# Cross-attention: subtracting the row maxima with one full product per key tile instead of a pair of products on 32 rows

## The chip, the cores and the metric

One NeuronCore of one Trainium2 chip runs the whole layer in one launch. The metric is the device time of one execution in microseconds (us); the number given for a kernel is the median of its runs.

## The reference, cut to what matters

The layer is a cross-attention, a causal self-attention and a feed-forward with low-rank adapters, each added to `x` (256 rows of 1024). The change lies in the cross-attention alone: 32 query heads in 8 groups of 4 attend to 4096 context rows and the 256 rows themselves, 4352 keys of 128 dimensions.

```python
scores = jnp.einsum('bhgqd,bhkd->bhgqk', qg, k) * scale
probs = jax.nn.softmax(scores.astype(jnp.float32), axis=-1).astype(q.dtype)
out = jnp.einsum('bhgqk,bhkd->bhgqd', probs, v)
```

A softmax is the same for any number that is subtracted from all scores of a query; the kernel subtracts an approximate maximum, so that the exponential stays in range.

## The kernel before, in words

Projections of queries, keys and values come first and leave their results in DRAM; then comes the cross-attention (function `cross_attention`), then its output projection, the self-attention and the feed-forward. Products that need float32 accuracy are split: each operand is held as a high and a low part of type float32r, and a product is three passes, high by high, high by low, low by high (`PASSES`).

The cross-attention is cut into 16 units (`UNITS`) of 2 heads by 256 queries, 512 columns together, one bank of PSUM wide. Each unit has 17 steps (`STEPS`), and a step handles a pair of key tiles of 128 keys, t = 0 and 1: 272 steps in all. Scores lie with the keys on partitions and the queries along the columns, so the maximum of a query has to be subtracted along the columns, with a row that is the same on all partitions. TensorE does that: it adds a product to the bank in which the scores accumulate.

The order of the work is written out by hand for each engine, with semaphores between them. TensorE's loop over units and steps (lines 1108 to 1122) issues in each step:

- `scores(u, s, 0)`: three products (line 1062) into one of five rotating banks, after `low_probs` of an earlier pair has freed it (`s_lo`);
- `beside(u, s, 0)`: the work of a slot, as below;
- `scores(u, s, 1)`: three products into the next bank;
- `subtract_max(u, s)` (lines 1065 to 1075): after a wait, two products with 32 rows each, on partitions 0 to 31 for the bank of t = 0 and 32 to 63 for that of t = 1; ones times `shift`, the row of negated maxima that stands alike on all 128 partitions. The second releases ScalarE (`s_s`);
- `beside(u, s, 1)`, then `weigh_values` of the pair two steps back: three products (line 1087) for each of its tiles, with `beside(u, s, 2)` between the two.

Slots (`SLOTS`, `MAX_PLACES`) are small pieces of work for the next or the last unit, laid at a place 0, 1 or 2 of a step; their products alternate between banks 6 and 7, each waiting until the one two before it was used (`s_used`). The 34 approximate maxima of the next unit (`maxima`, line 1017: queries by keys, high parts alone) take places 0 and 1 of steps 0 to 14, place 0 of step 15 and place 2 of steps 6, 8 and 10. The sum and the spread of the inverse sums of the last unit (lines 821 and 827) take place 2 of steps 2 and 4. The last slot of a unit is the shift at place 0 of step 16 (`SHIFT_AT`): `spread_shift` (line 1023), ones times the diagonals `spike` that hold the maxima, 128 by 128 by 512 columns.

VectorE reduces each product of maxima (line 1178), and after the last, at step 15, `spike_of` (lines 1181 to 1189) takes their maximum and multiplies the identity by it and by 1/32. At step 16 `take_shift` (line 1192) copies the spread from PSUM to `shift`. Its other work of a step is `low_probs` (line 1217), the low part of the exponentials. ScalarE works strictly in order: `exponential` (line 1137) waits for `s_s`, then `copy` (1150), then `high_probs` (1157). For every fifth pair the two banks are not neighbours, and each of these takes two instructions. GpSimd adds the copies up (line 1000).

Unit 0 has its maxima ahead of the loop (lines 1103 to 1106 on TensorE, 1234 to 1240 on VectorE). The last unit has no maxima of a next one; there VectorE also makes the copy (line 1231), and products of the output projection (`project`, line 182) stand between the steps. SyncE loads queries, keys and values of later units when `s_s` or `s_pv` has reached their step.

Of the kernel before, what the change touches and what calls it, by code (L numbers as in the profile page):

```python
# [30 lines left out]
P = 128  # L31
# [36 lines left out]
def over_last(ap, shape):  # L68

    return ap.unsqueeze(len(shape) - 1).broadcast_to(list(shape))  # L70
# [694 lines left out]

MAX_CHUNKS = CTX // BANK
MAX_SLOTS = ROW_TILES * UNIT_HEADS * MAX_CHUNKS + 2
SUM_AT, SPREAD_AT, SHIFT_AT = (2, 2), (4, 2), (STEPS - 1, 0)
MAX_PLACES = ([(s, place) for s in range(STEPS - 1) for place in range(3 if s in (6, 8, 10) else 2)])[:MAX_SLOTS]


def slot_numbers():

    slots = {}
    for u in range(UNITS):
        work = {}
        if u < UNITS - 1:  # L780
            work.update({at: ("max", k) for k, at in enumerate(MAX_PLACES)})
            work[SHIFT_AT] = ("shift", 0)
        if u > 0:
            work[SUM_AT] = ("sum", 0)
            work[SPREAD_AT] = ("spread", 0)
        for at in sorted(work):
            slots[(u, *at)] = (len(slots), *work[at])
    return slots
# [93 lines left out]
def cross_attention(core, shared, out, own, q_scratch, k_scratch, v_scratch, o_scratch):  # L882
# [19 lines left out]
    copies = core.sbuf("probs_copies", [P, 2, 2, BANK], stack=own)  # L902
    sums = core.sbuf("probs_sums", [P, 2, 2, BANK], stack=own)
    ones_r = core.sbuf("ones_f32r", [P, P], F32R, stack=own)
    spike = core.sbuf("minus_max_diagonal", [P, TILES, P], F32R, stack=own)
    shift = core.sbuf("minus_max_spread", [P, 2, BANK], F32R, stack=own)
    peaks = core.sbuf("chunk_max", [P, 2, TILES, MAX_CHUNKS + 1], stack=own)
    minus_max = core.sbuf("minus_max", [P, 2, TILES], stack=own)

# [2 lines left out]
    s_ones = core.sem("x_ones_f32r")  # L912
    s_first = core.sem("x_first_maxima_products")
    s_fmax = core.sem("x_first_maxima")
    s_fshift = core.sem("x_first_shift")
    s_slot = core.sem("x_slot_products")
    s_used = core.sem("x_slots_used")
    s_max = core.sem("x_max")
# [22 lines left out]
    with nc.Block() as block:  # L941
# [69 lines left out]
        @block.tensor  # L1011
        def _(eng):
            def maxima(u, k, bank):

                for c, chunk, at in max_columns(k):
                    width = at.stop - at.start
                    mm = eng.matmul(ps[:, bank, at], queries[:, u % 3, 0, c * P:(c + 1) * P],  # L1017
                                    keysT_hi[u // 2 % 2][:, chunk * BANK:chunk * BANK + width], start=True, stop=True)
                return mm

            def spread_shift(u, bank):
                eng.wait_ge(s_spike, u + 1)
                return eng.matmul(ps[:, bank, :], ones_r[:, :], spike[:, :, :].rearrange("p c n -> p (c n)"),
                                  start=True, stop=True)

            def wait_unit(u):
                eng.wait_ge(s_q[u % 3], 16 * (u // 3 + 1))
                if u % 2 == 0:
                    eng.wait_ge(s_khi[u // 2 % 2], 16 * (u // 4 + 1))

            def beside(u, s, place):

                if (u, s, place) not in SLOTS:
                    return
                number, kind, k = SLOTS[(u, s, place)]
                bank = AUX + number % 2
                wait(eng, s_used, number - 1)
                if kind == "max":
                    if k == 0:
                        wait_unit(u + 1)  # L1040
                    mm = maxima(u + 1, k, bank)
                elif kind == "shift":
                    mm = spread_shift(u + 1, bank)
                elif kind == "sum":
                    mm = outputs.sums(eng, u - 1, bank)
                else:
                    mm = outputs.spread(eng, u - 1, bank)
                mm.then_inc(s_slot, 1)

            def scores(u, s, t):  # L1050

                n = STEPS * u + s
                bank = (2 * n + t) % 5
                if n == 0:
                    eng.wait_ge(s_fmax, MAX_SLOTS)
                wait(eng, s_lo, n - 2 + t)
                wait(eng, s_lcopy, n - 2 + t - LAST_PAIR)
                if u % 2 == 0 and t == 0 and s in (0, EARLY):
                    eng.wait_ge(s_klo[s // EARLY], 16 * (u // 2 + 1))
                at = slice((2 * s + t) * P, (2 * s + t + 1) * P)  # L1060
                for i, (k, q) in enumerate(PASSES):
                    eng.matmul(ps[:, bank, :], (keysT_hi[u // 2 % 2], keysT_lo)[k][:, at], queries[:, u % 3, q, :],  # L1062
                               start=(i == 0), stop=False)

            def subtract_max(u, s):

                n = STEPS * u + s
                if u == 0:
                    eng.wait_ge(s_fshift, 1)
                else:  # L1070
                    eng.wait_ge(s_used, SLOTS[(u - 1, *SHIFT_AT)][0] + 1)
                for t in range(2):
                    at = slice(32 * t, 32 * (t + 1))
                    mm = eng.matmul(ps[:, (2 * n + t) % 5, :], ones_r[at, :], shift[at, u % 2, :], start=False, stop=True)  # L1074
                mm.then_inc(s_s, 1)

            def weigh_values(n, t):

                u, s = n // STEPS, n % STEPS
                if t == 0:  # L1080
                    eng.wait_ge(s_lo, n + 1)
                    if s == 0:
                        wait(eng, outputs.s_oc, u)
                    if u % 2 == 0 and s in (0, EARLY):
                        eng.wait_ge(s_v[s // EARLY], 16 * (u // 2 + 1))
                for i, (v, p) in enumerate(PASSES):
                    mm = eng.matmul(ps[:, O_BANK, :], values[:, v, 2 * s + t, :], probs[p][:, n % 3, t, :],  # L1087
                                    start=(s == 0 and t == 0 and i == 0), stop=(s == STEPS - 1 and t == 1 and i == 2))
                if t == 1:
                    mm.then_inc(s_pv, 1)  # L1090

            def project(t, c, g):
                if (t, c, g) == (0, 0, 0):
                    eng.wait_ge(s_used, len(SLOTS))
                if (t, c, g) == (1, 0, 0):
                    eng.wait_ge(s_lcopy, STEPS - 1)
                eng.wait_ge(out.s_o[c], 16)
                eng.wait_ge(out.s_wlo, out.HEADS * c + g + 1)
                return out.product(eng, ps, c, t, g, (c, g) == (0, 0), False)

            eng.wait_ge(s_ones, 1)
            wait_unit(0)
            for k in range(MAX_SLOTS):
                wait(eng, s_fmax, k - 4)
                maxima(0, k, k % 5).then_inc(s_first, 1)
            spread_shift(0, AUX + 1).then_inc(s_first, 1)

            for u in range(UNITS):
                for s in range(STEPS):
                    n = STEPS * u + s  # L1110
                    scores(u, s, 0)
                    beside(u, s, 0)
                    scores(u, s, 1)
                    subtract_max(u, s)
                    beside(u, s, 1)
                    if n >= 2:
                        weigh_values(n - 2, 0)
                    beside(u, s, 2)
                    if n >= 2:
                        weigh_values(n - 2, 1)  # L1120
                    if u == LAST and s in PRODUCT_AT:
                        project(0, *PRODUCT_AT[s])
            weigh_values(PAIRS - 2, 0)
            weigh_values(PAIRS - 2, 1)
            project(1, 0, 0)
            project(1, 0, 1).then_inc(out.s_mm, 1)
            project(1, 1, 0)
            weigh_values(PAIRS - 1, 0)
            weigh_values(PAIRS - 1, 1)
            project(1, 1, 1).then_inc(out.s_mm, 1)  # L1130
# [42 lines left out]
        def _(eng):  # L1173
# [7 lines left out]
            def spike_of(u):  # L1181
# [2 lines left out]
                eng.tensor_reduce(minus_max[:, u % 2, :], peaks[:, u % 2, :, :], AX.X, ALU.max,  # L1184
                                  negate=True).then_inc(s_max, 1)
                eng.wait_ge(s_max, u + 1)
                eng.scalar_tensor_tensor(out=spike[:, :, :], in0=core.ident[:, :].unsqueeze(1).broadcast_to(shape),
                                         scalar=1.0 / 32, in1=over_last(minus_max[:, u % 2, :], shape),
                                         op0=ALU.mult, op1=ALU.mult).then_inc(s_spike, 1)

            def take_shift(u, bank):
                return eng.tensor_copy(shift[:, u % 2, :], ps[:, bank, :])

            def use(u, s, place):

# [4 lines left out]
                eng.wait_ge(s_slot, number + 1)  # L1200
                if kind == "max":
                    ins = chunk_maximum(u + 1, k, bank)
                elif kind == "shift":
                    ins = take_shift(u + 1, bank)
                elif kind == "sum":
                    ins = outputs.invert(eng, bank)
                else:
# [28 lines left out]
                chunk_maximum(0, k, k % 5).then_inc(s_fmax, 1)  # L1236
            eng.wait_ge(s_fmax, MAX_SLOTS)
            spike_of(0)
            eng.wait_ge(s_first, MAX_SLOTS + 1)
            take_shift(0, AUX + 1).then_inc(s_fshift, 1)  # L1240

            for u in range(UNITS):
                for s in range(STEPS):
# [936 lines left out]
```

## Time and profile before

| | us |
|---|---|
| median of 3 runs | 2322.11 |
| lowest and highest run | 2319.25, 2327.93 |
| the profiled execution, its own time | 2323.95 |
| its span, from the first to the last instruction | 2322.1 |
| TensorE busy in the span | 2228.5 (96%) |

The profile is of one execution. The views used are the page's table of busy time, busy time by stretch, groups of instructions by line, one line's instructions, and the timeline of one engine, which merges neighbouring instructions of the same kind: the start of the first and the time from there to the end of the last. Matmuls overlap in the records, so a start less the start before it is what a matmul costs in a stream, not its duration.

### The profile page before, as it was taken

To read this page: it belongs to the slowest core of one execution; us is meant where nothing else is said; L and a number is where in the kernel's file an instruction comes from. 1 tells how busy PE (TensorE), PEld (TensorE's weight loads), DVE (VectorE), ACT (ScalarE), POOL (GpSimd) and SP (SyncE) were. 2 spreads that over 40 slices of the span, in tenths; PEclk is the share of its full clock that TensorE was granted. 3 is DMA by queue.
4 is the path that set the end of the run, shared out by engine and by line. 5 is a ranking of instruction groups with operands and counts; after the bars stand their busy time and mean duration, and the time that the engine had idled before them with its cause. 6 is when DMAs were issued, how large, how long until landed. Compare 5 with 4: busy or idle time off the path is not lost. (4 is left out here: it accounts for less than half of the span.)

```text
span 2322.1 us, 26240 instructions
## 1 busy us (share of the span) xinstructions
PE 2228.5 (96%) x10038; PEld 1704.4 (73%) x10038; DVE 1205.1 (52%) x1530; ACT 1123.0 (48%) x1419; POOL 761.8 (33%) x364
## 2 busy tenths in 40 slices
PE   7999999999999898999999999999999999888889
PEld 5888888888888775677777777777777776666567
DVE  5322222222222276666666666666666667444654
ACT  4111111111111252677777777777777776332543
POOL 0100000000000010466666666666666666400100
PEclk9999999999999998999999999999999999899899
DMA  7343443434343487013040221304021220374242
GB/s 236 94 132 106 120 124 102 132 94 135 97 128 94 142 295 282 23 42 150 10 172 19 75 107 65 127 10 173 19 99 83 80 100 1 100 270 173 77 67 91
DMA packets 207609, 258.03 MB, mean 111 GB/s; under 512 B 24576, under 2 KB 166144, under 8 KB 200352
## 3 DMA queue, kind: packets, MB, share of 16 engines
q1 hardware_dynamic: 207520, 256.85, 33.5%
q8 instruction: 56, 0.92, 0.2%
q14 instruction: 33, 0.27, 0.0%
HBM read 167.69 MB, written 89.13 MB: 111 GB/s over the span
## 5 line engine op out<-in xcount | busy, mean ns | idle before, releaser
L1000 POOL TENSOR_TENSOR probs_sums<-probs_sums,probs_copies 128x1024 f32<-128x1024 f32 x256 | 620.7, 2425 | 440.4 <-ACT probs_copies L1150 405.2
L1178 DVE TENSOR_REDUCE chunk_max<-psum 128x1 f32<-128x512 f32 (+1 forms) x544 | 370.1, 686 | 288.8 <-PE psum L1017 287.3
L1087 PE MATMUL psum<-probs_part,values 128*128 128x512 f32 x1632 | 444.4, 400 | 0.0
L1137 ACT ACTIVATE psum<-psum 128x1024 f32<-128x1024 f32 x326 | 277.6, 866 | 296.7 <-PE psum L1074 296.7
L426 PE MATMUL psum<-wk_part,key_rowsT_part 128*128 128x512 f32 x1632 | 383.4, 394 | 10.5 <-DVE wk_part L622 10.4
L426 PEld LDWEIGHTS psum<-wk_part,key_rowsT_part 128*128 128x128 f32 x1632 | 305.9, 189 | 74.3 <-issue 9.3
L1087 PEld LDWEIGHTS psum<-probs_part,values 128*128 128x128 f32 x1632 | 300.9, 188 | 72.9 <-issue 18.6
L1217 DVE TENSOR_TENSOR probs_part<-psum,probs_part 128x1024 fp32r<-128x1024 f32 x326 | 333.7, 1037 | 14.8 <-ACT probs_part L1157 14.7
L1062 PE MATMUL psum<-queries,keysT_hi 128*128 128x512 f32 x1088 | 337.8, 392 | 1.2 <-DVE probs_copies L1231 1.0
L401 POOL TENSOR_TENSOR rms_small<-rms_small,minus_half 128x8 f32<-128x8 f32 x42 | 68.8, 1637 | 817.7 <-DVE rms_small L642 817.7
L1157 ACT ACTIVATE probs_part<-psum 128x1024 fp32r<-128x1024 f32 x326 | 281.5, 885 | 0.4
L1150 ACT ACTIVATE probs_copies<-psum 128x1024 f32<-128x1024 f32 (+1 forms) x288 | 249.4, 883 | 7.7
L1017 PE MATMUL psum<-keysT_hi,queries 128*128 128x512 f32 (+1 forms) x576 | 241.8, 434 | 5.8 <-ACT ones_f32r L1160 4.2
L1062 PEld LDWEIGHTS psum<-queries,keysT_hi 128*128 128x128 f32 x1088 | 204.4, 189 | 45.5 <-issue 1.8
L1062 PE MATMUL psum<-queries,keysT_lo 128*128 128x512 f32 x544 | 212.7, 391 | 0.0
L639 DVE TENSOR_REDUCE rms_small<-squares 128x8 f32<-128x1024 f32 x42 | 51.2, 1219 | 279.6 <-ACT squares L530 279.6
L530 ACT ACTIVATE squares<-psum 128x1024 f32<-128x1024 f32 x42 | 43.1, 1027 | 312.9 <-PE psum L426 296.8
L426 PE MATMUL psum<-wv_part_last,key_rowsT_part 128*128 128x512 f32 x816 | 191.2, 390 | 2.4 <-DVE wv_part_last L622 2.4
L426 PE MATMUL psum<-wv_part_first,key_rowsT_part 128*128 128x512 f32 x816 | 191.1, 389 | 0.8 <-DVE wv_part_first L622 0.8
L426 PEld LDWEIGHTS psum<-wv_part_last,key_rowsT_part 128*128 128x128 f32 x816 | 153.0, 188 | 34.9 <-DVE wv_part_last L622 3.3
L426 PEld LDWEIGHTS psum<-wv_part_first,key_rowsT_part 128*128 128x128 f32 x816 | 153.0, 188 | 33.4 <-DVE wv_part_first L622 1.7
L1017 PEld LDWEIGHTS psum<-keysT_hi,queries 128*128 128x128 f32 x576 | 108.7, 191 | 81.8 <-DVE chunk_max L1178 59.0
(177 smaller groups left out, 1996.1 us busy)
## 6 DMA issues: line engine op xcount, KB each, us to landing
k_scratch<-q_part SPq DMA_DIRECT2D x68, 512.0 KB, 5.9
values<-v_scratch SPq DMA_DIRECT2D x8, 2304.0 KB, 8.5
v_scratch<-w_raw SPq DMA_DIRECT2D x34, 512.0 KB, 4.6
v_scratch<-v_out SPq DMA_DIRECT2D x34, 512.0 KB, 3.4
keysT_hi<-k_scratch SPq DMA_DIRECT2D x8, 2176.0 KB, 11.5
key_rows<-in_ctxT SPq DMA_DIRECT2D x32, 512.0 KB, 6.5
values<-v_scratch SPq DMA_DIRECT2D x8, 2048.0 KB, 8.4
wo_raw<-in_Wo SPq DMA_DIRECT2D x16, 1024.0 KB, 7.2
```

The costliest lines, as they stand in the source:

```text
L401: eng.tensor_tensor(small[:, 2, :], small[:, 1, :], core.minus_half[:, :], ALU.pow).then_inc(s_rms, 1)
L426: mm = eng.matmul(ps[:, bank + half, :], rowsT[s][:, par, k, :], piece(m, k)[:, half * BANK:(half + 1) * BANK], start=(k == 0 and n == 0), ...
L639: eng.tensor_reduce(small[:, 0, :], square[:, :].rearrange("p (h d) -> p h d", d=DIM), AX.X, ALU.add).then_inc(s_sum, 1)
L1000: eng.tensor_tensor(sums[:, u % 2, :, :], sums[:, u % 2, :, :], copies[:, adds(u, s) % 2, :, :], ALU.add).then_inc(s_add, 1)
L1017: mm = eng.matmul(ps[:, bank, at], queries[:, u % 3, 0, c * P:(c + 1) * P], keysT_hi[u // 2 % 2][:, chunk * BANK:chunk * BANK + width], st ...
L1062: eng.matmul(ps[:, bank, :], (keysT_hi[u // 2 % 2], keysT_lo)[k][:, at], queries[:, u % 3, q, :], start=(i == 0), stop=False)
L1087: mm = eng.matmul(ps[:, O_BANK, :], values[:, v, 2 * s + t, :], probs[p][:, n % 3, t, :], start=(s == 0 and t == 0 and i == 0), stop=(s == ...
L1137: ins = eng.activation(ps[:, banks, :], ps[:, banks, :], ACT.Exp)
L1150: ins = eng.activation(target[:, tiles, :], ps[:, banks, :], ACT.Copy)
L1157: ins = eng.activation(probs[0][:, n % 3, tiles, :], ps[:, banks, :], ACT.Copy)
L1178: return eng.tensor_reduce(peaks[:, u % 2, c:c + count, chunk], ps[:, bank, :].rearrange("p (c n) -> p c n", c=count), AX.X, ALU.max)
L1217: ins = eng.tensor_tensor(probs[1][:, n % 3, tiles, :], ps[:, banks, :], probs[0][:, n % 3, tiles, :].bitcast(F32), ALU.subtract)
```

## The change

`shift` and all that makes it are gone: the slot at step 16, `spread_shift`, `take_shift`, the semaphore of the first one and `subtract_max`. Instead `spike` has a buffer for each parity of the unit, holds the identity times the maxima without the factor 1/32, and each call of `scores` ends with a fourth product into its bank, ones times the four diagonals (128 rows by 512 columns). The wait for `spike` stands once for a unit, ahead of its first such product.

```diff
-SUM_AT, SPREAD_AT, SHIFT_AT = (2, 2), (4, 2), (STEPS - 1, 0)
+SUM_AT, SPREAD_AT = (2, 2), (4, 2)
...
-            work[SHIFT_AT] = ("shift", 0)
...
-    spike = core.sbuf("minus_max_diagonal", [P, TILES, P], F32R, stack=own)
-    shift = core.sbuf("minus_max_spread", [P, 2, BANK], F32R, stack=own)
+    spike = core.sbuf("minus_max_diagonal", [P, 2, TILES, P], F32R, stack=own)
...
-            def spread_shift(u, bank):
-                eng.wait_ge(s_spike, u + 1)
-                return eng.matmul(ps[:, bank, :], ones_r[:, :], spike[:, :, :].rearrange("p c n -> p (c n)"),
-                                  start=True, stop=True)
...
                 for i, (k, q) in enumerate(PASSES):
                     eng.matmul(ps[:, bank, :], (keysT_hi[u // 2 % 2], keysT_lo)[k][:, at], queries[:, u % 3, q, :],
                                start=(i == 0), stop=False)
-
-            def subtract_max(u, s):
-
-                n = STEPS * u + s
-                if u == 0:
-                    eng.wait_ge(s_fshift, 1)
-                else:
-                    eng.wait_ge(s_used, SLOTS[(u - 1, *SHIFT_AT)][0] + 1)
-                for t in range(2):
-                    at = slice(32 * t, 32 * (t + 1))
-                    mm = eng.matmul(ps[:, (2 * n + t) % 5, :], ones_r[at, :], shift[at, u % 2, :], start=False, stop=True)
-                mm.then_inc(s_s, 1)
+                if s == 0 and t == 0:
+                    eng.wait_ge(s_spike, u + 1)
+                mm = eng.matmul(ps[:, bank, :], ones_r[:, :], spike[:, u % 2, :, :].rearrange("p c n -> p (c n)"),
+                                start=False, stop=True)
+                if t == 1:
+                    mm.then_inc(s_s, 1)
...
-            spread_shift(0, AUX + 1).then_inc(s_first, 1)
...
-                    subtract_max(u, s)
...
-                eng.scalar_tensor_tensor(out=spike[:, :, :], in0=core.ident[:, :].unsqueeze(1).broadcast_to(shape),
-                                         scalar=1.0 / 32, in1=over_last(minus_max[:, u % 2, :], shape),
-                                         op0=ALU.mult, op1=ALU.mult).then_inc(s_spike, 1)
-
-            def take_shift(u, bank):
-                return eng.tensor_copy(shift[:, u % 2, :], ps[:, bank, :])
+                eng.tensor_tensor(spike[:, u % 2, :, :], core.ident[:, :].unsqueeze(1).broadcast_to(shape),
+                                  over_last(minus_max[:, u % 2, :], shape), ALU.mult).then_inc(s_spike, 1)
...
-            eng.wait_ge(s_first, MAX_SLOTS + 1)
-            take_shift(0, AUX + 1).then_inc(s_fshift, 1)
```

## Rows read from the trace of the kernel before

**Rows 1.** The page's busy time by engine, and the granted TensorE clock by slice
```profile
PE 2228.5 (96%) x10038; PEld 1704.4 (73%) x10038; DVE 1205.1 (52%) x1530; ACT 1123.0 (48%) x1419; POOL 761.8 (33%) x364
...
PEclk9999999999999998999999999999999999899899
```
**Rows 2.** Busy time by stretch: PE, PEld, DVE, ACT, POOL (instructions), granted clock, DMA share, GB/s
```profile
932.00:937.00 5.00, 4.46 (x11) 2.79 (x11) 1.87 (x3) 0.00 (x0) 0.00 (x0) 0.50 0.02 7
1010.00:1950.00 940.00, 940.00 (x3992) 672.82 (x3992) 634.05 (x857) 709.40 (x856) 592.31 (x266) 1.00 0.21 81
```
**Rows 3.** Groups by line, 1010 to 1950 us: count, busy, mean ns, idle before and releaser
```profile
L1137 ACT ACTIVATE psum<-psum 128x1024 f32<-128x1024 f32 (+1 forms) x286 | 242.9, 864 | 222.0 <-PE psum L1074 222.0
...
L1074 PE MATMUL psum<-minus_max_spread,ones_f32r 32*128 32x512 f32 x476 | 118.7, 495 | 0.0
...
L1074 PEld LDWEIGHTS psum<-minus_max_spread,ones_f32r 32*128 32x128 f32 x476 | 43.9, 181 | 84.2 <-issue 84.2
```
**Rows 4.** Timeline of PE, one step with maxima at places 0 and 1 (start, length)
```profile
1402.74 0.50 PE L1074 MATMUL psum<-minus_max_spread,ones_f32r 32*128 32x512 f32 x2
...
1405.34 0.39 PE L1062 MATMUL psum<-queries,keysT_lo 128*128 128x512 f32 x1
1405.57 0.39 PE L1017 MATMUL psum<-keysT_hi,queries 128*128 128x512 f32 x1
1405.80 0.62 PE L1062 MATMUL psum<-queries,keysT_hi 128*128 128x512 f32 x2
1406.25 0.39 PE L1062 MATMUL psum<-queries,keysT_lo 128*128 128x512 f32 x1
1406.57 0.50 PE L1074 MATMUL psum<-minus_max_spread,ones_f32r 32*128 32x512 f32 x2
1406.99 0.50 PE L1017 MATMUL psum<-keysT_hi,queries 128*128 128x512 f32 x1
1407.33 0.85 PE L1087 MATMUL psum<-probs_part,values 128*128 128x512 f32 x3
```
**Rows 5.** Timeline of PE, the last step of unit 14 and the first of unit 15
```profile
1934.94 0.40 PE L1062 MATMUL psum<-queries,keysT_lo 128*128 128x512 f32 x1
1935.18 0.39 PE L1023 MATMUL psum<-minus_max_diagonal,ones_f32r 128*128 128x512 f32 x1
1935.41 0.61 PE L1062 MATMUL psum<-queries,keysT_hi 128*128 128x512 f32 x2
...
1938.78 0.62 PE L1062 MATMUL psum<-queries,keysT_hi 128*128 128x512 f32 x2
1939.23 0.39 PE L1062 MATMUL psum<-queries,keysT_lo 128*128 128x512 f32 x1
...
1939.98 0.50 PE L1087 MATMUL psum<-probs_part,values 128*128 128x512 f32 x1
```
**Rows 6.** Timeline of DVE at the same place: the maxima of unit 15
```profile
1933.78 0.18 DVE L1184 TENSOR_REDUCE minus_max<-chunk_max 128x4 f32<-128x36 f32 x1
1933.99 0.69 DVE L1187 SCALAR_TENSOR_TENSOR minus_max_diagonal<-ident,minus_max 128x512 fp32r<-128x512 f32 x1
```
**Rows 7.** Timeline of PE at the start of unit 0
```profile
932.54 0.79 PE L1023 MATMUL psum<-minus_max_diagonal,ones_f32r 128*128 128x512 f32 x1 [3.15 <-DVE minus_max_diagonal L1187]
933.13 1.05 PE L1062 MATMUL psum<-queries,keysT_hi 128*128 128x512 f32 x2
933.99 0.63 PE L1062 MATMUL psum<-queries,keysT_lo 128*128 128x512 f32 x1
...
937.57 0.72 PE L1062 MATMUL psum<-queries,keysT_hi 128*128 128x512 f32 x2
```
**Rows 8.** Timeline of PE in the last unit: the output projection's first product
```profile
1979.48 2.90 PE L182 MATMUL psum<-wo_part,oT_parts 128*128 128x512 f32 x6 [7.50 <-issue]
```
**Rows 9.** Timeline of DVE: the low part of the pair of rows 4
```profile
1410.43 1.21 DVE L1217 TENSOR_TENSOR probs_part<-psum,probs_part 128x1024 fp32r<-128x1024 f32 x1
```
**Rows 10.** Group by line, 1010 to 1950 us: the spread of the inverse sums
```profile
L827 PE MATMUL psum<-inverse_sums_diagonal,ones 128*128 128x512 f32 x28 | 14.3, 592 | 0.0
```

More of the change, by code:

```diff
@@ L914, in cross_attention @@
     s_fmax = core.sem("x_first_maxima")
-    s_fshift = core.sem("x_first_shift")
     s_slot = core.sem("x_slot_products")
@@ L1041, in beside @@
                     mm = maxima(u + 1, k, bank)
-                elif kind == "shift":
-                    mm = spread_shift(u + 1, bank)
                 elif kind == "sum":
@@ L1202, in use @@
                     ins = chunk_maximum(u + 1, k, bank)
-                elif kind == "shift":
-                    ins = take_shift(u + 1, bank)
                 elif kind == "sum":
```

## The prediction

> **What bounds the kernel now.** I read the page's busy table first: TensorE is busy for 96% of the span, VectorE and ScalarE for about half, and its granted clock stands at the top digit nearly throughout [rows 1]. Busy matmuls overlap, so that share proves little; the next view is busy time by stretch. From 1010 to 1950 us, inside units 1 to 15, TensorE has no idle time at all (940.00 of 940.00) at a granted clock of 1.00, its level of 2.4 GHz, while ScalarE is busy for 709, VectorE for 634 and GpSimd for 592 us [rows 2]. The groups by line say how many steps that is: 476 products on 32 rows (L1074), two a step, so 238 steps of 3.95 us; ScalarE has 2.98 us of work in one, VectorE 2.66, GpSimd 2.49. And they say who waits for whom: ScalarE stood for 222.0 us, 0.93 us a step, until L1074 let it go [rows 3]. So the cross-attention is bound by the rate at which TensorE takes its products, and what a product costs is the distance between two starts.
>
> The timeline of one step gives these distances. Four neighbours in the plain stream, from 1405.34 to 1406.25, take 0.91 us, **0.2275 us each**, although one lasts 0.39. Around the pair on 32 rows the stream breaks: the last score product starts at 1406.25, the pair at 1406.57, the maxima behind it at 1406.99 and the values' first at 1407.33: 0.32, 0.42 and 0.34 us where 0.23 would do [rows 4]. The two of the pair themselves start together: their busy time is 118.7 us for 238 pairs, 0.50 us a pair, and one alone lasts 0.495 [rows 3]. The weight loads show the same break from the other side: the loader stood idle for 84.2 us ahead of the 238 pairs, 0.35 us each [rows 3]. So weights for the pair are not loaded while the product ahead still runs, as they are in the rest of the stream.
>
> By the Trainium skill, page TensorEngine Tiling (Array Packing), section Key Properties, changing the tiling mode drains TensorE; the rows agree with 0.32 and 0.42 us at its two edges, and by that rule both go with the pair.
>
> **The change, part by part.** The work per step becomes 16 products of one shape. Their price is not a guess: line 1023 is the same product, ones times the four diagonals in float32r, and it sits in the old stream once a unit. It starts 0.24 us after a score product, and the next score product starts 0.23 us after it [rows 5]. I take 0.2275 for each new one; as a higher bound 0.24.
>
> *Steps with maxima at place 1* (steps 0 to 14 of units 0 to 14: 225). Before, from the start of the last score product to that of the first values product: 1407.33 − 1406.25 = 1.08 us. After, three distances of 0.2275 (score, spike, maxima) are 0.68, and the spike of t = 0 adds 0.23 between t = 0's scores and its slot: 0.91. Each gives back 0.17 us: 225 × 0.17 = 38.3 us.
>
> *Steps without* (15 and 16 of units 0 to 14: 30). From 1939.23 to 1939.98 there is 0.75 us [rows 5]; after, 3 × 0.2275 = 0.68. 30 × 0.067 = 2.0 us. The 17 steps of unit 15 are of this kind too, but the output projection's first product comes after 7.50 us of idle TensorE [rows 8]. That wait is for stores and loads that hang on VectorE's and GpSimd's work, so what TensorE saves ahead of it turns into wait; I count only the 8 steps from there on: 0.5 us.
>
> *The shift slot* goes 15 times inside the stream: 1935.41 − 1934.94 = 0.47, less the 0.23 that stays, 0.24 us [rows 5]: 3.6 us. Its copy on VectorE (take_shift) is off the path and counts nothing; what hides it is the same 0.93 us of slack, and it leaves, so no cover is lost.
>
> *The start of unit 0.* Before, line 1023 waits for the diagonals until 932.54, and the second step begins at 937.57 [rows 7]. Making the diagonals takes 0.90 us [rows 6], so the maxima were complete at about 931.6; an interval of 5.97 us. After, the scores may start at 931.6, the diagonals come 0.9 us later while three score products run, and the step has ten products ahead of the next scores. They cost 0.43 here (two in 0.86, 933.13 to 933.99 [rows 7], at a granted clock of 0.50, the 1.2 GHz level [rows 2]): 4.3 us. Gain 1.7 us.
>
> *The new wait*, on spike at the first score group of a unit: all later products queue behind it, and behind these ScalarE. For unit 15 the diagonals are ready at 1933.99 + 0.69 = 1934.68 [rows 6], and the product that needs them would come at 1938.78 [rows 5]: 4.1 us of cover, so nothing. The double buffer moves no other step; DMA triggers on SyncE hang on step counts and all move together.
>
> *What is late next.* ScalarE gets a pair after the second spike. Before, the pair of rows 4 started at 1406.57, and its low part was done at 1411.64 [rows 9], 5.07 us after the product; the first product that waits for it, the scores of t = 1 two steps on, starts 2 × 3.83 − 0.77 = 6.89 us after (1406.57 − 1402.74, and 1406.57 − 1405.80 [rows 4]). Slack 1.8 us. After, a step is about 3.66 us and the point comes at 2 × 3.66 − 0.68 = 6.64, with the latency the same or shorter: 1.5 us left. ScalarE's 0.93 us a step falls to some 0.75. So nothing new binds.
>
> **Sum:** 38.3 + 2.0 + 0.5 + 3.6 + 1.7 = 46.1 us. The profiled execution took 2323.95 us, 1.8 above its median of 2322.11; less 46.1 it would be 2277.9, and the median **2276 us**.
>
> At 0.24 for each of the 544 new products the sum loses 6.8 us: 2283. A price under 0.2275 no row shows. The timelines' two decimals leave 0.01 us in each difference of starts, 2.6 us over 255 steps; the wait ahead of the output projection may give 0.6 (9 steps of 0.067) after all; the runs lie from 2.9 below their median to 5.8 above it. Below, 2276 − 2.6 − 0.6 − 2.9 gives 2270, above, 2283 + 5.8 gives 2289: the forecast's own range.
>
> **The rivals.**
>
> *Slower: two where there was one.* The pair runs as one product: two starts together. If the edges are not the pair's but belong to this place in the stream (the change to ones as weights, the end of an accumulation, the wait that ScalarE's release brings), they stay, and the spike of t = 0 is simply one more product: 272 × 0.2275 = 61.9 us, less 3.6 and 1.7: +57, 2379 us. It decides if the three distances from score to values stay above 1.08 − 0.23 = 0.85 us, against 0.68 forecast. Against it: line 1023 has the same weights, and a wait, and shows no edge on either side [rows 5]. For it: only once a unit, and it began an accumulation, where the new one ends it. Chance 5%.
>
> By the Trainium skill, page TensorE: Matmul & The Clock Gate, section Part 3, small products in different row groups run concurrently, starts some 4 ns apart; by that alone the change gives up a free product a step, which is this rival. The trace agrees on the concurrency (0.50 us for two), but shows that it is paid for at the edges.
>
> *Slower price of the product.* The nearest other product of ones times diagonals, line 827, lasts 592 ns against 0.39 and comes in two instructions a spread [rows 10]. It is of float32 without splitting, the new one of float32r. If the new one had that price the kernel would lose; line 1023 speaks against it, and I put it within the 5%.
>
> *A smaller gain: ScalarE and VectorE take over.* If the slack of 0.75 us is used up in some steps (pairs whose banks are apart, steps with three slots or the sums), half of the gain in steps turns into waits of the scores for the low parts: −23 us, 2299. For it: TensorE, ScalarE and VectorE hand each pair on in a ring of five banks. Against: 1.5 us of slack on the longest path. Chance 12%.
>
> *No effect.* If TensorE were held by the ring of banks and not by its stream, its edges would be filled from elsewhere and nothing moves: 2322. Against it: ScalarE's 222 us of waiting for TensorE. Chance 4%.
>
> **How the numbers follow.** Forecast 79%. A difference under 0.5%, about 11.6 us, could hardly be told from none here. Forecast and smaller gain lie beyond it: 0.91 faster; no effect 0.04; slower 0.05. The range reaches from the forecast's own low end to the smaller gain's time: 2270 to 2299.
>
> **What would show it.** In the new profile the starts from the last score product of t = 1 through spike and maxima to the values should be 0.23 apart, a step with two maxima 3.66 us; the weight loader's idle time ahead of the spike near nothing; TensorE without idle time in the middle; ScalarE waiting less per step, but still waiting for TensorE. Wrong would be: gaps of 0.3 us or more at the spike, or scores that wait for low parts.

## The result, and the profile after

The changed kernel takes 2267.67 us (median of 4 runs, 2266.92 to 2268.81) against 2322.49 us before: a ratio of 0.9762, 95% interval 0.9743 to 0.9781. The gain of 54.8 us has the forecast's sign and cause, but the forecast was 46.1, and its range ended at 2270: the result lies 2.3 us below it.

The page of the kernel after, with the lines that answer to [rows 1] and to the groups that matter here (line 1119 is the exponential, 1071 the values, 1056 the new product):

```profile
PE 2173.0 (96%) x10022; PEld 1777.1 (78%) x10022; DVE 1192.2 (53%) x1514; ACT 1123.3 (50%) x1419; POOL 761.7 (34%) x364
...
L1071 PE MATMUL psum<-probs_part,values 128*128 128x512 f32 x1632 | 434.6, 394 | 0.0
...
L1119 ACT ACTIVATE psum<-psum 128x1024 f32<-128x1024 f32 x326 | 277.6, 866 | 239.8 <-PE psum L1056 239.7
...
L1056 PE MATMUL psum<-minus_max_diagonal,ones_f32r 128*128 128x512 f32 x544 | 212.6, 391 | 0.0
```

Look at the values: the same 1632 products, which the change does not touch, had 444.4 us busy at 400 ns each before:

```profile
L1087 PE MATMUL psum<-probs_part,values 128*128 128x512 f32 x1632 | 444.4, 400 | 0.0
```

Now busy time in the stretch from the first score product of unit 1 to that of unit 15, 14 whole units; of the kernel before,

```profile
998.28:1938.10 939.82, 939.82 (x3992) 672.68 (x3991) 634.09 (x860) 711.07 (x859) 592.79 (x266) 1.00 0.22 82
```

and of the kernel after, columns as in [rows 2]:

```profile
992.51:1881.97 889.46, 889.46 (x3977) 734.21 (x3976) 621.75 (x846) 711.11 (x859) 592.41 (x267) 1.00 0.23 87
```

A unit goes from 67.13 to 63.53 us, 3.60 less, with TensorE without idle time and at the same granted clock of 1.00 in both. In the groups by line of the same stretch after, the weight loader's idle time ahead of the new product answers to the 84.2 us ahead of the pair [rows 3], and ScalarE's wait to its 222.0:

```profile
L1119 ACT ACTIVATE psum<-psum 128x1024 f32<-128x1024 f32 (+1 forms) x286 | 242.9, 864 | 170.7 <-PE psum L1056 170.7
...
L1056 PEld LDWEIGHTS psum<-minus_max_diagonal,ones_f32r 128*128 128x128 f32 x476 | 89.4, 188 | 18.7
```

The loader waits for nothing but its turn (18.7 us for 476 loads, 0.04 each), and ScalarE still waits for TensorE, 170.7 / 238 = 0.72 us a step. The timeline of TensorE, one step, answers to [rows 4]:

```profile
1323.54 0.39 PE L1052 MATMUL psum<-queries,keysT_lo 128*128 128x512 f32 x1
1323.77 0.39 PE L1056 MATMUL psum<-minus_max_diagonal,ones_f32r 128*128 128x512 f32 x1
1323.99 0.39 PE L1014 MATMUL psum<-keysT_hi,queries 128*128 128x512 f32 x1
1324.22 1.52 PE L1071 MATMUL psum<-probs_part,values 128*128 128x512 f32 x6
1325.58 0.62 PE L1052 MATMUL psum<-queries,keysT_hi 128*128 128x512 f32 x2
...
1327.39 0.39 PE L1056 MATMUL psum<-minus_max_diagonal,ones_f32r 128*128 128x512 f32 x1
```

Score, spike, maxima and values start 0.23 us apart, and a step is 1327.39 − 1323.77 = 3.62 us.

What no merged row shows are the distances of the single starts. Read from the two traces for one step each, from the scores of t = 1 to those of the next step (h and l are score products with the high and the low part of the keys, S the pair, D the new product, M maxima, v values; the number is the ns to the next start):

```
before  h227 h227 l318 S3 S424 M339 v224 v231 v236 v228 v232 v231 h227 h227
after   h227 h227 l226      D227 M226 v227 v227 v227 v226 v227 v227 h226 h227
```

Besides the three edges (318, 424 and 339 ns here) there is a tail: the products behind them, four to six in most steps, run at 224 to 236 ns, 231 on average, and only then come back to 227. Behind the new product there is none.

### The profile page after: what moved, and what is told of

It reads as the page before. It is cut to its first block and busy times, and to the rows that moved or that the text cites. A ratio compares the mean times of both kernels' runs of the same rounds, so it can differ in the third digit from the quotient of the medians.

```text
span 2265.0 us, 26177 instructions
## 1 busy us (share of the span) xinstructions
PE 2173.0 (96%) x10022; PEld 1777.1 (78%) x10022; DVE 1192.2 (53%) x1514; ACT 1123.3 (50%) x1419; POOL 761.7 (34%) x364
## 5 line engine op out<-in xcount | busy, mean ns | idle before, releaser
L1071 PE MATMUL psum<-probs_part,values 128*128 128x512 f32 x1632 | 434.6, 394 | 0.0
L1014 PE MATMUL psum<-keysT_hi,queries 128*128 128x512 f32 (+1 forms) x576 | 217.3, 394 | 5.3 <-ACT ones_f32r L1142 4.2
L1056 PE MATMUL psum<-minus_max_diagonal,ones_f32r 128*128 128x512 f32 x544 | 212.6, 391 | 0.0
```

Source lines behind the costliest of these rows:

```text
L1056: mm = eng.matmul(ps[:, bank, :], ones_r[:, :], spike[:, u % 2, :, :].rearrange("p c n -> p (c n)"), start=False, stop=True)
```

## The experiments

**One: the pair on all rows, in its old place.** This separates the row mode from everything else that the change moves.

```diff
-                    at = slice(32 * t, 32 * (t + 1))
+                    at = slice(0, P)
...
-                                         scalar=1.0 / 32, in1=over_last(minus_max[:, u % 2, :], shape),
+                                         scalar=1.0 / P, in1=over_last(minus_max[:, u % 2, :], shape),
```

> The kernel before, with the pair left in its place but on all 128 rows (scale 1/128 instead of 1/32). Theory A, the edges and the slow products behind them belong to the switch of row mode: the step becomes 16 products at 0.227 us, the values behind the pair run at 0.227 instead of 0.231, a unit takes the changed kernel's 63.53 us plus 0.23 for the shift product, 63.8 us; some 2272 to 2273 us. Theory B, only the three edges belong to the row mode and the slow values products are the values' own: a unit 64.2 us, about 2279 us. Theory C, the edges belong to this place in the stream: 272 more products of 0.2275 us, about 2384 us.

Measured: 2270.43 us (ratio 0.9773, 0.9756 to 0.9789), a unit 63.77 us. Its groups by line:

```profile
L1087 PE MATMUL psum<-probs_part,values 128*128 128x512 f32 x1632 | 434.4, 394 | 0.0
...
L1074 PE MATMUL psum<-minus_max_spread,ones_f32r 128*128 128x512 f32 x544 | 167.7, 389 | 0.0
...
L1074 PEld LDWEIGHTS psum<-minus_max_spread,ones_f32r 128*128 128x128 f32 x544 | 102.3, 188 | 21.6
```

Theory A in each number: with nothing but the rows changed (and the scale with them), the loader's wait is gone, and the values fall from 400 to 394 ns as in the changed kernel. Theories B and C fall. Of the change, the removal of the shift slot is worth the 0.23 us a unit between 63.77 and 63.53.

**Two: both products on the same 32 rows.** The edit is `at = slice(0, 32)` in the same line.

> The kernel before, with both products of the pair on rows 0 to 31. If the two run together only because they stand on different rows, the second starts some 0.2 us or more after the first and the edges stay: 272 times 0.21 to 0.23 us more, 2380 us. If rows of 32 overlap in any case: 2322 us.

Measured, in one run: 2383.65 us, 61.6 more than before's 2322.01 beside it, or 0.23 us a step. The timeline of TensorE, one step:

```profile
1424.54 0.39 PE L1062 MATMUL psum<-queries,keysT_lo 128*128 128x512 f32 x1
1424.86 0.73 PE L1074 MATMUL psum<-minus_max_spread,ones_f32r 32*128 32x512 f32 x2
1425.51 1.64 PE L1087 MATMUL psum<-probs_part,values 128*128 128x512 f32 x6
```

The two now start 335 ns apart (mean) instead of 3, so different rows are what lets them run together. The Trainium skill, page TensorE: Matmul & The Clock Gate, section Part 3, puts such starts some 4 ns apart on different row groups; the 3 ns agree. The distance from the second to what follows fell from 425 to 321 ns: the sum is what was expected, its parts are not.

**Three: each new product on 32 rows.** Two edges a step instead of one; the edit is `ones_r[0:32, :], spike[0:32, ...]` in the changed kernel.

> The changed kernel, with each of the 544 new products on rows 0 to 31 alone (it leaves out the subtraction for the other 96 queries of each tile). It doubles the suspected cost: two switches to row mode and back in a step. Theory A: each product with maxima behind it costs 0.32 + 0.42 + 0.34 instead of 0.68 us, 0.40 more for 465 of them, 0.29 more for the 79 without, and some 0.02 us of slow products behind each: about 215 us more, 2480 us. Theory C, no edge belongs to the row mode: 2268 us, since a product of 32 rows streams the same 512 columns.

Measured, in one run: 2493.78 us, 226 more than the changed kernel, 215 expected. The timeline shows a single product with the edges of the pair:

```profile
1525.01 0.39 PE L1052 MATMUL psum<-queries,keysT_lo 128*128 128x512 f32 x1
1525.33 0.50 PE L1056 MATMUL psum<-minus_max_diagonal,ones_f32r 32*128 32x512 f32 x1
1525.76 0.50 PE L1014 MATMUL psum<-keysT_hi,queries 128*128 128x512 f32 x1
1526.10 0.62 PE L1052 MATMUL psum<-queries,keysT_hi 128*128 128x512 f32 x2
```

0.32, 0.43 and 0.34 us: the edges need no second product beside it. A product on 32 rows is no shorter (0.50 us where a full one is recorded with 0.39), and it costs 0.4 us more than a full one where the products beside it are full.

**Four: other products behind the pair.** The values go ahead of it, so that maxima and the next step's scores stand behind it.

```diff
+                    if n >= 2:
+                        weigh_values(n - 2, 0)
+                        weigh_values(n - 2, 1)
                     subtract_max(u, s)
                     beside(u, s, 1)
-                    if n >= 2:
-                        weigh_values(n - 2, 0)
                     beside(u, s, 2)
-                    if n >= 2:
-                        weigh_values(n - 2, 1)
```

> The kernel before, with the six values products of a step moved ahead of the pair, so that the maxima and then the scores of the next step stand behind it. Theory A, the products behind any break run slow for a while: now the score products behind the pair take 0.231 us and the values 0.227; the time stays within 8 us of 2322. Theory B, the values are slow by themselves: they stay at 0.231 and the scores at 0.227. ScalarE gets its pair 1.4 us later in the step, which leaves about 0.5 us of slack, so scores may wait for low parts a little.

Measured, in one run: 2348.09 us. The starts of one step, as above, and the group of the values on its page:

```
values first  v226 v227 v227 v226 v227 v318 S4 S426 M338 h236 h228 l232 M231 h227 h227 l226 v227
```

```profile
L1087 PE MATMUL psum<-probs_part,values 128*128 128x512 f32 x1632 | 417.6, 391 | 0.0
```

The tail moved with the edge: now scores and maxima run at 228 to 236 and the values at 227, 391 ns long. So it is the place behind the edge that is slow, not the values. The time misses what theory A gave it by 18 us, and not mainly at the slack of 0.5 us that I had worked out for ScalarE's chain. A unit takes 68.61 us instead of 67.13, 1.48 more. The waits of TensorE (PE) and its weight loader from 1000 to 1900 us, 13 units, name the places: engine and line, what ended the wait, us in total, times, longest.

```profile
PEld psum L1017 <- DVE chunk_max L1177: 12.5, 39, 0.4
PE psum L1023 <- DVE minus_max_diagonal L1186: 7.5, 13, 0.8
```

The maxima of a step now come later, and what hangs on them comes late: the shift product starts 0.97 us behind the score product ahead of it instead of 0.23, which with the late product behind it is 0.82 us a unit; and three maxima a unit start late, with VectorE's reductions as what ended the loader's wait, 0.48 us a unit. Other late starts, scores that wait for low parts among them, make 0.2 us at most.

**Five: 64 rows.** The pair on rows 0 to 63 and 64 to 127, with the scale 1/64.

> The kernel before, with the pair on 64 rows each (0 to 63 and 64 to 127, scale 1/64). If the edges belong to leaving the full array in rows, whatever the size of the part: the same three distances of 0.32, 0.42 and 0.34 us, 2322 us within 4. If they grow with the number of parts, the distances shrink and the time lies between 2270 and 2315 us.

Measured, in one run: 2324.38 us; mean distances 319, 428 and 337 ns; values at 400 ns again. So leaving the full array costs the same for parts of 32 and of 64 rows. The Trainium skill, page TensorEngine Tiling (Array Packing), section Key Properties, says that changing the mode drains TensorE; these distances agree.

**Six: no new products at all.** The third score product closes the bank instead.

> The changed kernel without the 544 new products (it leaves out the subtraction of the maxima). If TensorE's stream alone binds, it takes 544 times 0.227 us less: 2267.7 - 123.5 = 2144 us, with ScalarE's idle time a step down to about 0.1 us. If the ring of TensorE, ScalarE and VectorE is near its own limit, scores wait for low parts and the time stays above 2200 us.

Measured, in one run: 2146.61 us, 121 less than the changed kernel, a unit 55.83. The page's group of the exponential:

```profile
L1117 ACT ACTIVATE psum<-psum 128x1024 f32<-128x1024 f32 x326 | 278.8, 870 | 124.0 <-PE psum L1052 123.2
```

Without 0.45 us a step TensorE is still the bound: the ring of five banks had room for the whole gain and more. This measures the cover that the rival of a smaller gain put in doubt.

**Seven and eight: the other break in the stream.** In the changed kernel the largest break left in a unit is the float32 spread of the inverse sums: the starts around its two instructions stand 234, 428, 28 and 638 ns apart, and a tail follows. (Short tails also stand behind the last two maxima of a unit, which are split into two products of 256 columns each, before and after alike.) Two float32r products, of a high and a low part, could take its place:

```diff
+        for n in range(2):
+            mm = eng.matmul(self.ps[:, bank, :], self.ones_r[:, :], self.diag_part[:, n, :, :].rearrange("p c n -> p (c n)"),
+                            start=(n == 0), stop=(n == 1))
...
+            ins = eng.tensor_tensor(self.diag_part[:, n, :, :], self.core.ident[:, :].unsqueeze(1).broadcast_to(shape),
+                                    over_last(self.inverse_part[:, n, :].bitcast(F32), shape), ALU.mult)
```

> The changed kernel, with the spread of the inverse sums as two float32r products (high and low part of the inverse sums) in the place of one float32 product, which takes two instructions. In the changed kernel the starts around it stand 234, 428, 28 and 638 ns apart, and seven or so products behind it run at 0.231 to 0.236. If a break costs its edges and the slow products behind it, and float32 makes one too: 0.42 us and some 0.04 us less in each of 15 units, 6.9 us, 2261 us, and plain values behind it. If the two instructions stream at their own rate anyhow, or VectorE's three more instructions a unit delay it: 2267 us or more.

Measured: 2270.33 us (ratio 0.9776, 0.9762 to 0.9789), a unit 63.70: nothing gained. The break itself is gone (values at 390 ns), but VectorE made a new one. Its timeline, and TensorE's at that place:

```profile
1323.39 3.39 DVE L848 TENSOR_TENSOR verse_sums_diagonal_part<-ident,inverse_sums_part 128x512 fp32r<-128x512 f32 x2
1326.71 0.68 DVE L1183 TENSOR_REDUCE chunk_max<-psum 128x1 f32<-128x512 f32 x1
1327.31 1.21 DVE L1216 TENSOR_TENSOR probs_part<-psum,probs_part 128x1024 fp32r<-128x1024 f32 x1
```

```profile
1327.90 0.39 PE L1037 MATMUL psum<-keysT_hi,queries 128*128 128x512 f32 x1
1328.57 0.74 PE L1075 MATMUL psum<-queries,keysT_hi 128*128 128x512 f32 x2 [0.28 <-DVE probs_part L1216]
```

The two diagonals took 3.39 us in one piece, the low part came late, and the scores started 0.67 us behind the maxima instead of 0.23. It is the first of the two that was long: its start lies 0.17 us behind that of an addition of GpSimd. In the changed kernel the one diagonal starts 0.23 us ahead of that addition, takes 0.69 us, and it is the addition that takes longer, 2.72 us instead of 2.40; timelines of VectorE and GpSimd:

```profile
1321.58 0.69 DVE L838 TENSOR_TENSOR inverse_sums_diagonal<-ident,inverse_sums 128x512 f32<-128x512 f32 x1
```

```profile
1321.81 2.72 POOL L997 TENSOR_TENSOR probs_sums<-probs_sums,probs_copies 128x1024 f32<-128x1024 f32 x1 [1.22 <-ACT probs_copies L1132]
```

The two small instructions that split the inverse sums (0.17 and 0.16 us) pushed the diagonal behind the addition's start. That reading came after the runs; an order that puts the diagonals ahead of the addition was not run. I moved the second diagonal a step on:

> As e8_spread_parts, with VectorE's second diagonal one step later, behind the low part of that step, so that the two (3.39 us together beside a GpSimd addition in e8) no longer stand in one piece ahead of a low part. If that piece was what made the scores wait (0.44 us and slow products behind, once a unit), the wait goes and the float32 break's 0.42 and 0.04 us a unit show: 63.1 us a unit, 2261 us. If any further VectorE work in these steps makes the scores wait: a unit stays at 63.5 to 63.7, 2267 us or more.

Measured: 2285.20 us (0.9837, 0.9822 to 0.9853), a unit 64.66. Each of the two diagonals alone still takes long beside an addition of GpSimd, and now the spread itself waits for the second: it starts 1.6 us behind the values product ahead of it on average. VectorE's timeline and GpSimd's:

```profile
1329.44 2.79 DVE L851 TENSOR_TENSOR verse_sums_diagonal_part<-ident,inverse_sums_part 128x512 fp32r<-128x512 f32 x1
...
1334.48 2.27 DVE L851 TENSOR_TENSOR verse_sums_diagonal_part<-ident,inverse_sums_part 128x512 fp32r<-128x512 f32 x1
```

```profile
1329.27 2.40 POOL L1022 TENSOR_TENSOR probs_sums<-probs_sums,probs_copies 128x1024 f32<-128x1024 f32 x1 [1.22 <-ACT probs_copies L1157]
1333.80 2.40 POOL L1022 TENSOR_TENSOR probs_sums<-probs_sums,probs_copies 128x1024 f32<-128x1024 f32 x1 [2.13 <-ACT probs_copies L1157]
```

The time is the rival's, 2267 us or more, but the wait is another than it named: the scores no longer wait, the spread does. In these two orders the further VectorE work costs at least what the break did. The changed kernel, beside it on the same chip, was to show what the scatter is:

> The changed kernel itself, on the same chip and beside the run above: 2267.7 us within its scatter of 2 us; a unit 63.53 us.

Measured: 2265.39 us (0.9749, 0.9731 to 0.9767), a unit 63.53. No version here beats it.

## Why the prediction was right or wrong

*The bound.* Right: TensorE's stream, before and after; the sixth experiment shows how far its cover reaches.

*The price of a new product.* Right: 0.227 us; the higher bound of 0.24 was not needed. It came from line 1023 [rows 5], which stood in the tail of a pair: 0.232 and 0.231 us on average over 14 units.

*The edges.* Right that they are the row mode's: experiments one and three show it, and five that 64 rows cost the same. One reading went too far: the pair's weight loads start with the pair, at 1406.57, and the product ahead, 0.39 us from 1406.25 [rows 4], is recorded until 1406.64. The ends of products are modelled, so that the loads waited for its end is not shown; the loader's 0.35 us of idle time is. On average over the middle units the edges measure 319, 425 and 338 ns; two decimals of one step gave 1.08 for what is 1.085 on average, and 0.2275 for 0.227. So a step with maxima behind the pair gives 0.177 back instead of 0.17, 0.1 us a unit.

*The step that failed: the products from the first values product on, counted as plain.* The working priced the stream up to the start of the first values product and let the six values run at 0.2275 us before and after. Before, they did not. Over the starts of 12 middle units, the products that the working took for plain cost 0.56 us a unit more before than after, in two parts.

In the two steps of a unit without maxima behind the pair, the first values product stands in their place, and it takes the third edge: 337 ns on average where 227 would do, 0.22 us a unit. The working had counted two edges there, 0.75 against 0.68 us. Starts of such a step, as above:

```
before  h226 h227 l318 S4 S423 v339 v224 v231 v236 v228 v233
after   h227 h226 l227 D226 v227 v227 v227 v226 v227 v227
```

The other 0.34 us a unit is the tail behind the edges of all 17 steps. With the edges at their averages the unit's account closes: 15 × 0.177 + 2 × 0.175 + 0.236 for the shift slot is 3.24, the tail 0.34, together 3.58 of 3.60 measured; the forecast had 2.92. Over 15 units, the third edge is 3.3 us of what was missed, the tail 5.1 and the rounding 1.5. Had they been counted, the sum would have been 56 us, and the median 2266. A row had it: the values last 400 ns as a group, and the score products, of the same shape, 391 and 392 on the same page:

```profile
L1062 PE MATMUL psum<-queries,keysT_hi 128*128 128x512 f32 x1088 | 337.8, 392 | 1.2 <-DVE probs_copies L1231 1.0
L1062 PE MATMUL psum<-queries,keysT_lo 128*128 128x512 f32 x544 | 212.7, 391 | 0.0
```

*The start and the last unit.* From unit 0's maxima (931.6 by the working) to its second step was 5.97 us; after, from 930.46 to 934.89, it is 4.43, 4.3 forecast. The timeline after:

```profile
930.46 1.22 PE L1052 MATMUL psum<-queries,keysT_hi 128*128 128x512 f32 x2 [2.19 <-DVE chunk_max L1160]
...
934.89 0.87 PE L1052 MATMUL psum<-queries,keysT_hi 128*128 128x512 f32 x2
...
1922.82 2.90 PE L182 MATMUL psum<-wo_part,oT_parts 128*128 128x512 f32 x6 [7.88 <-issue]
```

The wait ahead of the output projection grew from 7.50 [rows 8] to 7.88 us: what was saved ahead of it turned into wait, but not all of it. From unit 15's first product to the projection the profiled execution took 0.54 us less, where the sum counted nothing and its low end 0.6. Behind the projection's first product, to the last values product, it took 1.6 us less, 0.5 forecast. The third edge accounts for most of that difference: these 8 steps have no maxima, and 8 × 0.175 is 1.4.

*The new wait.* Right: the diagonals of unit 15 were ready at 1878.73 + 0.69 = 1879.42 and needed at 1882.65, 3.2 us later where 4.1 were forecast; timelines of VectorE and TensorE after:

```profile
1878.73 0.69 DVE L1169 TENSOR_TENSOR minus_max_diagonal<-ident,minus_max 128x512 fp32r<-128x512 f32 x1
```

```profile
1882.65 0.39 PE L1056 MATMUL psum<-minus_max_diagonal,ones_f32r 128*128 128x512 f32 x1
```

*The rivals.* Two products where there was one: the first experiment is this rival's own test, and it came out at 2270 us, where this rival gave it 2384. The concurrency that it gives up is real, worth 61.6 us by the second experiment, but it was paid for in edges and tails. The price of float32 did not appear. A smaller gain and no effect: ScalarE kept 0.72 us of wait a step, 0.75 forecast.

*The range.* Its low end of 2270 took in rounding, the last unit and the runs' scatter, but no bound for products that the change does not touch. That is the error in it.

## What to carry to other kernels

Two small products that run together on separate rows save one product, but in a stream of full products the pair has to earn back the way into and out of the row mode; here that came to 0.18 us a step more than the product saved, and some 0.02 us more in the products behind. When an irregular instruction is taken out of a dense stream, price its neighbours too: compare the mean duration of the same shape behind it with that far from it, since a few ns on each of a thousand products is a term of the sum. A float32r product is cheap only if what makes its operand is: two diagonals on VectorE in the place of one, beside an addition of GpSimd, cost all that the better product gave. Look at where such an instruction starts against its neighbour, not only at how long it is.

## What the hardware showed that I had not expected

Behind a break the stream of products stays slow for a while: four to nine products, where no new break cuts the tail short, at 224 to 236 ns instead of 227. They can be values, scores or maxima; the tail stands behind the pair, behind a single product on 32 rows and behind the float32 spread. Behind two products on the same 32 rows it is two products long (232 and 231 ns). Why, no run here shows.

Two products on the same 32 rows start 335 ns apart, farther than two full ones (227), and leaving them costs 321 ns against 425 behind a pair on separate rows.

An elementwise product of 128 x 512 from and to SBUF on VectorE takes 0.69 us alone, and 2.1 to 2.9 us where it starts during an addition of GpSimd (2.40 us); it then ended 0.55 us after that addition had. Where it started 0.23 us ahead of the addition, it kept its 0.69 us and the addition took 2.72.
